# Three edits in three stages of a two-layer language-model tower on one core: earlier turns, summed squares, a mask added by VectorE

## The chip, the cores and the metric

The kernel is one program on one core of a Trainium2 chip. The core has TensorE (PE) for matmuls, VectorE (DVE), ScalarE (ACT) and GpSimd (POOL) for elementwise work, and SyncE (SP), which issues most DMAs. The metric is device time in microseconds. Kernels are compared by the medians of several timed executions. A profile is one further execution, with its own time.

## The reference, cut to what matters

The input is 16 sequences of 512 tokens, width 256. The tower runs five stages one after another over all of it: rotary embedding with attention, a low-rank MLP, a ternary feed-forward net, a state-space layer, and a mixture of two experts with a shared one. The parts that the change touches:

```
# attention, 16 heads of width 16
scores = einsum('bhse,bhte->bhst', Q, K) * scale
scores = where(causal, scores, -1e9)
attn = softmax(scores, axis=-1)

# ternary feed-forward, 256 -> 1024 -> 256
x_norm = x / (sqrt(mean(x*x)) + EPS)       # before each of the two products
h = gelu(x_norm @ ternary(w_up).T)
y = (h / (sqrt(mean(h*h)) + EPS)) @ ternary(w_down).T

# mixture: shared expert plus the one that the gate picks for each token
h = relu(masked @ w1 + b1);  expert_out = h @ w2 + b2
out = routing_output + relu(xf @ sw1 + sb1) @ sw2 + sb2
```

## The kernel before, in words

Each stage is a function with its own semaphores, and each engine runs its own program, written out by hand; engines meet only at semaphores. There is no planner: the order of work is that of the loops below. Every engine takes its instructions strictly in order.

**Attention** (`attention_phase`). A step u is four heads of one sequence, 64 steps in all. A step has ten pieces i = 0 to 9. Each piece fills one PSUM bank with causal blocks of scores: pieces 0 to 3 hold one block row of 512 keys each (`SCORES`), pieces 4 to 7 one of 384 and one of 128, pieces 8 and 9 two of 256. For each block row `scores` issues the product of `q_rows` and `k_rows`, then a second 128x128 product that adds the mask (`mask16`) to the diagonal block (L835). `maximum` on VectorE (L711, L716) takes the negated row maximum of each block row into `neg_max`: one instruction for each of the 12 block rows of pieces 0 to 7, and one for both block rows of piece 8 or 9. When a step's maxima are complete, TensorE turns them (L802, at piece 1 of the step before the one that uses them), ScalarE and VectorE split them into two bf16 rows, and SP carries them through DRAM into two extra rows of `q_rows`. `turned_scores` then computes the transposed scores with the maximum already subtracted; it has mask products of its own (L852). ScalarE exponentiates (L594), and `weigh` multiplies by the values. The scores of step u+2 (`LEAD`) are issued between the turned scores of step u. `ps_s` has three banks (scores wait for `max_done` of three pieces before), `ps_t` two (turned scores wait for `exp_done` of two pieces before). Between pieces stand the projections, turns and outputs of `work_at`.

**Ternary feed-forward** (`ffn_phase`). A step s is one sequence, and k = 0 to 7 are blocks of 128 of the 1024 hidden units. TensorE: `up(k+2)`, four matmuls of 512 columns; `squares(k-1)`; `down(k)`, eight of 256. ScalarE applies Gelu twice to each block, once into `hid` and once, rounded, into `hid_hi`; VectorE subtracts into `hid_lo` (L1538). GpSimd multiplies `hid` by itself into `hid_sq` (L1405), and `squares` adds up each block over the partitions with four products by a column of ones (L1598), which the trace counts as eight. `ps_hid` has two banks, the other buffers four (`RING`). The next sequence is prepared on the way: VectorE takes moments after k=0, GpSimd the `rstd` after its own k=0, VectorE `xn` at k=2, ScalarE the squares of `xn` at k=3 (L1431), GpSimd their root after its k=4, VectorE `xr` at k=5, and TensorE turns it in two parts at k=5 and k=6 (`TURN_AT`) through one bank, `ps_turn`. ScalarE and VectorE take both parts at k=7 (`TAKE_AT`). The first `up` of the next sequence waits for the last of them. `mean_squares` (at k=0 of the next step) and `finish` (at k=2, `FINISH_AT`) scale and store the output.

**Mixture** (`moe_phase`). 33 tiles of 512 tokens: 16 in order through the shared expert, 17 sorted through the chosen one. In tile t, k = 0 to 7: `first` of two blocks ahead (`LOOKAHEAD`), six matmuls of 512; `second` of block k, twelve of 256; at `TURN_AT` = (3, 5) the turn of half of the next tile. ScalarE and VectorE take a turned half two blocks later, that is after their k=5 and k=7. The first product of tile t+1 is issued at k=6 and waits for both halves (`turn_lo`). In tiles 0 to 6 VectorE also takes moments (k=0, 1) and gate scores (k=4 to 7, L2666) of later tiles. For the sorted tiles GpSimd scatters the last output, gathers the partial sums and the next weights, adds the bias and gathers the rows of the tile after next, in this order.

## Time and profile before

| | us |
|---|---|
| median of 3 timed runs | 4486.77 (4486.23 to 4494.52) |
| the profiled execution's own time | 4495.33 |
| its span, first to last instruction | 4493.5 |
| PE busy | 3886.1 (86%) |
| DVE busy | 2584.4 (58%) |
| ACT busy | 1879.3 (42%) |
| POOL busy | 1767.5 (39%) |

Shares of the span are means over five stages with different limits. Attention ends at about 1015 us of the span, the ternary stage runs from about 1471 to 1899, the mixture from about 3560 to the end.

### The profile page before, as it was taken

To read this page: it belongs to the slowest core of one execution; us is meant where nothing else is said; L and a number is where in the kernel's file an instruction comes from. 1 tells how busy PE (TensorE), PEld (TensorE's weight loads), DVE (VectorE), ACT (ScalarE), POOL (GpSimd) and SP (SyncE) were. 2 spreads that over 40 slices of the span, in tenths; PEclk is the share of its full clock that TensorE was granted. 3 is DMA by queue.
4 is the path that set the end of the run, shared out by engine and by line. 5 is a ranking of instruction groups with operands and counts; after the bars stand their busy time and mean duration, and the time that the engine had idled before them with its cause. 6 is when DMAs were issued, how large, how long until landed. Compare 5 with 4: busy or idle time off the path is not lost. (4 is left out here: it accounts for less than half of the span.)

```text
span 4493.5 us, 66199 instructions
## 1 busy us (share of the span) xinstructions
PE 3886.1 (86%) x25535; PEld 3124.1 (70%) x25535; DVE 2584.4 (58%) x5049; ACT 1879.3 (42%) x3254; POOL 1767.5 (39%) x1583
## 2 busy tenths in 40 slices
PE   5799999995775899879989999899999588899998
PEld 5466666664554888757777777777777577788887
DVE  2577777755665556556655556665555555335444
ACT  0355555554554444333323232332323233445554
POOL 4677777611221555411111122111112344616765
PEclk9899999997887899889989999998999799999999
DMA  4455555532222111110000000000000332523442
GB/s 79 93 121 115 115 118 118 122 65 70 64 64 76 38 38 39 37 38 10 10 10 20 10 10 10 10 10 10 20 10 5 112 122 99 59 88 136 144 143 80
DMA packets 191473, 285.41 MB, mean 64 GB/s; under 512 B 24929, under 2 KB 172456, under 8 KB 182456
## 3 DMA queue, kind: packets, MB, share of 16 engines
q1 hardware_dynamic: 173800, 211.84, 18.9%
q0 software_dynamic: 17360, 69.34, 5.0%
q8 instruction: 204, 3.34, 0.3%
q14 instruction: 109, 0.89, 0.1%
HBM read 189.32 MB, written 93.39 MB: 63 GB/s over the span
## 5 line engine op out<-in xcount | busy, mean ns | idle before, releaser
L594 ACT ACTIVATE att_weights<-att_ps_t 128x512 f32<-128x512 f32 x640 | 369.5, 598 | 224.8 <-PE att_ps_t L852 222.3
L711 DVE TENSOR_REDUCE att_neg_max<-att_ps_s 128x1 f32<-128x512 f32 (+2 forms) x768 | 359.7, 505 | 144.5 <-PE att_ps_s L835 144.5
L2629 ACT ACTIVATE moe_hid<-moe_ps_hid,moe_b_col 128x512 f32<-128x512 f32 x264 | 181.7, 688 | 394.8 <-PE moe_ps_hid L85 387.4
L83 PE MATMUL moe_ps_out<-moe_w_hi,moe_hid_hi 128*128 128x256 f32 x1056 | 305.4, 289 | 25.9 <-DVE moe_hid_lo L2744 25.8
L2744 DVE TENSOR_TENSOR moe_hid_lo<-moe_hid,moe_hid_hi 128x512 fp32r<-128x512 f32 x264 | 190.6, 727 | 206.2 <-ACT moe_hid_hi L2632 206.1
L85 PE MATMUL moe_ps_out<-moe_w_hi,moe_hid_lo 128*128 128x256 f32 x1056 | 302.0, 286 | 0.0
L84 PE MATMUL moe_ps_out<-moe_w_lo,moe_hid_hi 128*128 128x256 f32 x1056 | 301.2, 285 | 0.0
L833 PE MATMUL att_ps_s<-att_k_rows,att_q_rows 96*128 96x512 bf16 (+3 forms) x1024 | 273.3, 307 | 19.6 <-DMA att_k_rows<-att_heads 15.7
L83 PE MATMUL moe_ps_hid<-moe_xT_hi,moe_w_hi 128*128 128x512 f32 x528 | 220.3, 417 | 75.5 <-DVE moe_xT_lo L2727 75.5
L850 PE MATMUL att_ps_t<-att_q_rows,att_k_rows 98*128 98x512 bf16 (+3 forms) x1024 | 272.7, 306 | 1.1 <-ACT att_weights L594 1.1
L83 PEld LDWEIGHTS moe_ps_out<-moe_w_hi,moe_hid_hi 128*128 128x128 f32 x1056 | 203.4, 193 | 51.9 <-DVE moe_hid_lo L2744 41.1
L1405 POOL TENSOR_TENSOR ffn_hid_sq<-ffn_hid 128x512 f32<-128x512 f32 x128 | 157.1, 1233 | 182.2 <-ACT ffn_hid_hi L1458 180.0
L1859 POOL TENSOR_TENSOR ssm_a_tri<-ssm_triangles,ssm_a 128x512 f32<-128x512 f32 x128 | 136.5, 1075 | 209.1 <-PE ssm_ps_decay L2217 183.6
L84 PE MATMUL moe_ps_hid<-moe_xT_lo,moe_w_hi 128*128 128x512 f32 x528 | 213.0, 403 | 0.0
L85 PE MATMUL moe_ps_hid<-moe_xT_hi,moe_w_lo 128*128 128x512 f32 x528 | 212.9, 403 | 0.0
L84 PEld LDWEIGHTS moe_ps_out<-moe_w_lo,moe_hid_hi 128*128 128x128 f32 x1056 | 202.7, 192 | 10.0
L1951 ACT ACTIVATE ssm_decay<-ssm_ps_decay 128x512 f32<-128x512 f32 x128 | 74.8, 597 | 308.4 <-PE ssm_ps_y L2239 307.4
L85 PEld LDWEIGHTS moe_ps_out<-moe_w_hi,moe_hid_lo 128*128 128x128 f32 x1056 | 202.3, 192 | 0.0
L835 PE MATMUL att_ps_s<-att_mask,att_ident 128*128 128x128 bf16 x1024 | 196.1, 223 | 0.0
L852 PE MATMUL att_ps_t<-att_ident,att_mask 128*128 128x128 bf16 x1024 | 193.6, 221 | 0.0
L1842 POOL TENSOR_SCALAR ssm_var_eps<-ssm_moments 128x4 f32<-128x4 f32 x16 | 3.6, 227 | 482.7 <-DVE ssm_moments L1981 482.7
L850 PEld LDWEIGHTS att_ps_t<-att_q_rows,att_k_rows 98*128 98x128 bf16 x1024 | 101.1, 99 | 126.7 <-issue 52.8
(383 smaller groups left out, 11957.1 us busy)
## 6 DMA issues: line engine op xcount, KB each, us to landing
att_heads<-att_head_split SPq DMA_DIRECT2D x64, 384.0 KB, 2.5
att_k_rows<-att_heads SPq DMA_DIRECT2D x192, 128.0 KB, 7.1
att_q_rows<-att_heads SPq DMA_DIRECT2D x32, 384.0 KB, 4.5
h<-att_h SPq DMA_DIRECT2D x16, 512.0 KB, 5.7
att_q_rows<-att_heads SPq DMA_DIRECT2D x32, 256.0 KB, 5.4
attended<-att_xb SPq DMA_DIRECT2D x16, 512.0 KB, 3.2
mlp_x<-attended SPq DMA_DIRECT2D x16, 512.0 KB, 6.0
mlp_res<-h SPq DMA_DIRECT2D x16, 512.0 KB, 5.3
```

The costliest lines, as they stand in the source:

```text
L83: pe.matmul(out, w_hi, x_hi, start=first, stop=False, skip_group_check=shared_bank)
L84: pe.matmul(out, w_hi, x_lo, start=False, stop=False, skip_group_check=shared_bank)
L85: return pe.matmul(out, w_lo, x_hi, start=False, stop=last, skip_group_check=shared_bank)
L594: act.activation(weights[:, n % PT_SLOTS, :], ps_t[:, n % BANKS_T, :], ACT.Exp).then_inc(exp_done, 1)
L711: done = dve.tensor_reduce(neg_max[:, u % 3, TT * j + qt:TT * j + qt + 1], bank[:, at:at + (qt + 1) * P], AX_X, ALU.max, negate=True)
L833: pe.matmul(out, q_rows[0:KS, place, qt * P:(qt + 1) * P], k_rows[0:KS, place, 0:(qt + 1) * P], start=True, stop=False, skip_group_check=True)
L835: mm = pe.matmul(out[:, qt * P:(qt + 1) * P], ident16[:, :], mask16[:, :], start=False, stop=True, skip_group_check=True)
L850: pe.matmul(out, k_rows[0:KT, place, kt * P:(kt + 1) * P], q_rows[0:KT, place, kt * P:SEQ], start=True, stop=False, skip_group_check=True)
L852: mm = pe.matmul(out[:, 0:P], mask16[:, :], ident16[:, :], start=False, stop=True, skip_group_check=True)
L1405: pool.tensor_tensor(hid_sq[:, k % RING, :], hid[:, k % RING, :], hid[:, k % RING, :], ALU.mult).then_inc(sq_done.sem, 1)
L2629: act.activation(hid[:, h % RING, :], ps_hid[:, h % RING, :], ACT.Relu, bias=b1_col[:, n % 3, k:k + 1])
L2744: dve.tensor_tensor(hid_lo[:, h % RING, :], hid[:, h % RING, :], hid_hi[:, h % RING, :], ALU.subtract).then_inc(hid_split, 1)
```

## The change

In attention the mask products of `scores` go; VectorE adds a mask `mask_wide` (zeros, and the 128 masked columns last) to each block row and takes its maximum in one `tensor_tensor_reduce`, 16 in a step. The sign is turned later, where the maxima are split. The mask products of `turned_scores` stay. In the ternary stage ScalarE squares each block (its Square is in the table already loaded), the first one straight into an accumulator `sq_acc`, GpSimd adds the other seven, and TensorE sums once per sequence, after `down(0)` of the next. `mean_squares` moves to k=1, `finish` to k=3, GpSimd's `norm` behind its first add (k=1) and `hidden_rms` to k=2. In the mixture `TURN_AT` is (1, 3).

```diff
@@ attention_phase
+        max_cols = sb("max_cols", [P, 3, P])
+        masked, mask_wide = sb("masked", [P, 3, SEQ]), sb("mask_wide", [P, SEQ])
...
-                    act.activation(max_rows[0:4 * TT, s % 2, 0, :], bank_of(w)[0:4 * TT, 0:P], ACT.Copy).then_inc(max_hi, 1)
+                    act.activation(max_rows[0:4 * TT, s % 2, 0, :], bank_of(w)[0:4 * TT, 0:P], ACT.Copy, scale=-1.0).then_inc(max_hi, 1)
...
+            dve.memset(mask_wide[:, 0:SEQ - P], 0.0).then_inc(mask_made, 1)
             dve.wait_ge(consts_in, 16 * CONSTS)
+            dve.tensor_copy(mask_wide[:, SEQ - P:SEQ], mask_in[:, :]).then_inc(mask_made, 1)
...
-                if i < 8:
-                    at = 0
-                    for j, qt in SCORES[i]:
-                        done = dve.tensor_reduce(neg_max[:, u % 3, TT * j + qt:TT * j + qt + 1], bank[:, at:at + (qt + 1) * P],
-                                                 AX_X, ALU.max, negate=True)
-                        at += (qt + 1) * P
-                else:
-                    j = SCORES[i][0][0]
-                    done = dve.tensor_reduce(neg_max[:, u % 3, TT * j + 1:TT * j + 2 + TT:TT], bank.rearrange("p (j c) -> p j c", j=2),
-                                             AX_X, ALU.max, negate=True)
+                at = 0
+                if n >= 3:
+                    dve.wait_ge(max_done, n - 2)
+                for j, qt in SCORES[i]:
+                    size = (qt + 1) * P
+                    done = dve.tensor_tensor_reduce(masked[:, n % 3, at:at + size], bank[:, at:at + size], mask_wide[:, SEQ - size:SEQ], 1.0,
+                                                    -3.0e38, ALU.add, ALU.max, max_cols[:, u % 3, TT * j + qt:TT * j + qt + 1])
+                    at += size
...
-                    pe.matmul(out, q_rows[0:KS, place, qt * P:(qt + 1) * P], k_rows[0:KS, place, 0:(qt + 1) * P],
-                              start=True, stop=False, skip_group_check=True)
-                    mm = pe.matmul(out[:, qt * P:(qt + 1) * P], ident16[:, :], mask16[:, :], start=False, stop=True,
-                                   skip_group_check=True)
+                    mm = pe.matmul(out, q_rows[0:KS, place, qt * P:(qt + 1) * P], k_rows[0:KS, place, 0:(qt + 1) * P],
+                              start=True, stop=True, skip_group_check=True)
@@ ffn_phase
-    FINISH_AT = 2
+    MEAN_AT, FINISH_AT = 1, 3
...
# GpSimd
-                for k in range(K):
-                    wait(pool, hid_act, s, k + 1)
-                    wait(pool, sq_summed, s, k + 1 - RING)
-                    pool.tensor_tensor(hid_sq[:, k % RING, :], hid[:, k % RING, :], hid[:, k % RING, :],
-                                       ALU.mult).then_inc(sq_done.sem, 1)
-                    if k == 0 and not last:
+                for k in range(1, K):
+                    wait(pool, sq_done, s, k + 1)
+                    wait(pool, sq_added, s, k - 1)
+                    pool.tensor_tensor(sq_acc[:, slot, :], sq_acc[:, slot, :], hid_sq[:, (k - 1) % RING, :],
+                                       ALU.add).then_inc(sq_added.sem, 1)
+                    if k == 1 and not last:
                         norm(s + 1)
-                    if k == 1 and not first:
+                    if k == 2 and not first:
                         hidden_rms(s - 1)
...
# ScalarE
+            def square(s, slot, k):
+                wait(act, hid_act, s, k + 1)
+                if k == 0:
+                    wait(act, sq_summed, s, -1)
+                    act.activation(sq_acc[:, slot, :], hid[:, 0, :], ACT.Square).then_inc(sq_done.sem, 1)
+                    return
...
+                act.activation(hid_sq[:, (k - 1) % RING, :], hid[:, k % RING, :], ACT.Square).then_inc(sq_done.sem, 1)
...
                     act.activation(hid_hi[:, k % RING, :], ps_hid[:, k % PS_RING, :], ACT.Gelu).then_inc(hid_act.sem, 1)
+                    square(s, slot, k)
...
# VectorE
-                    if k == 0 and not first:
+                    if k == MEAN_AT and not first:
                         mean_squares(s - 1)
...
# TensorE
-            def squares(s, k):
+            def squares(s, slot):
+                wait(pe, sq_added, s, K - 1)
+                wait(pe, h_ms_done, s, 0)
                 for t in range(TT):
-                    mm = pe.matmul(ps_sq[:, t:t + 1], hid_sq[:, k % RING, t * P:(t + 1) * P], ones[:, 0:1],
-                                   start=(k == 0 and t == 0), stop=(k == K - 1), skip_group_check=True)
+                    mm = pe.matmul(ps_sq[:, t:t + 1], sq_acc[:, slot, t * P:(t + 1) * P], ones[:, 0:1],
+                                   start=(t == 0), stop=True, skip_group_check=True)
...
-                    if k:
-                        squares(s, k - 1)
                     down(s, slot, k)
+                    if k == 0 and not first:
+                        squares(s - 1, 1 - slot)
...
-                squares(s, K - 1)
             over_steps(pe, step)
+            squares(SEQS - 1, (SEQS - 1) % 2)
@@ moe_phase
-    TURN_AT = (3, 5)
+    TURN_AT = (1, 3)
```

## Rows read from the trace of the kernel before

**Rows 1.** Busy time by stretch: length, five engines (instructions), granted clock, DMA.
```profile
138.00:1000.00 862.00, 828.55 (x7644) 545.44 (x7641) 589.56 (x1395) 500.63 (x936) 543.18 (x515) 0.99 0.52 111
1048.00:1428.00 380.00, 287.07 (x1174) 216.39 (x1172) 254.56 (x402) 209.39 (x335) 102.49 (x62) 0.87 0.19 60
1471.00:1890.00 419.00, 396.87 (x2627) 360.63 (x2625) 248.21 (x532) 196.15 (x420) 225.50 (x202) 0.93 0.11 36
3560.00:3815.00 255.00, 208.97 (x1204) 183.49 (x1203) 155.44 (x464) 88.83 (x141) 123.48 (x96) 0.91 0.35 120
3815.00:4492.00 677.00, 610.09 (x3842) 542.11 (x3840) 301.10 (x419) 346.73 (x536) 384.90 (x309) 0.98 0.37 108
```

**Rows 2.** TensorE's instructions in attention, in order of time: start, duration.
```profile
500.60 0.22 PE L835 MATMUL att_ps_s<-att_mask,att_ident 128*128 128x128 bf16 x1
500.66 0.22 PE L833 MATMUL att_ps_s<-att_k_rows,att_q_rows 96*128 96x128 bf16 x1
```

**Rows 3.** VectorE's groups in attention by form: busy us, mean ns, idle before.
```profile
L711 DVE TENSOR_REDUCE att_neg_max<-att_ps_s 128x1 f32<-128x512 f32 x256 | 169.1, 682 | 67.9 <-PE att_ps_s L835 67.9
...
L711 DVE TENSOR_REDUCE att_neg_max<-att_ps_s 128x1 f32<-128x128 f32 x256 | 71.9, 281 | 0.0
...
L676 DVE TENSOR_TENSOR att_v_wide<-att_ps_w,att_vb_all 128x512 f32<-128x512 f32 x32 | 22.1, 692 | 34.6 <-PE att_ps_w L85 34.6
```

**Rows 4.** VectorE in the mixture, in order of time.
```profile
3620.80 0.08 DVE L2666 DVE_READ_ACCUMULATOR2_ANT moe_score<- 128x1 f32 x1
3621.03 0.43 DVE L2666 CUSTOM_DVE_ANT_0 moe_score_work<-moe_xn,moe_gates 128x256 f32<-128x256 f32 x1
3621.38 0.08 DVE L2666 DVE_READ_ACCUMULATOR2_ANT moe_score<- 128x1 f32 x1
3621.38 0.69 DVE L2744 TENSOR_TENSOR moe_hid_lo<-moe_hid,moe_hid_hi 128x512 fp32r<-128x512 f32 x1
```

**Rows 5.** Waits in attention: who waited for whom, us in total, times, longest.
```profile
PE att_ps_w L802 <- DVE att_neg_max L716: 27.4, 14, 13.8
```

**Rows 6.** GpSimd and VectorE in the mixture at the same moment, in order of time.
```profile
3721.36 2.34 POOL L2513 TENSOR_TENSOR moe_pg<-moe_pg,moe_b_sum 128x1024 f32<-128x1024 f32 x1
...
3721.42 2.56 DVE L2666 CUSTOM_DVE_ANT_0 moe_score_work<-moe_xn,moe_gates 128x256 f32<-128x256 f32 x1 [1.05 <-POOL moe_xn L2505]
```

**Rows 7.** TensorE in the ternary stage, in order of time.
```profile
1683.85 0.95 PE L1598 MATMUL ffn_ps_sq<-ffn_ones,ffn_hid_sq 128*128 128x1 f32 x8
1684.66 0.48 PE L1577 MATMUL ffn_ps_hid<-ffn_xT_hi,ffn_w_up 128*128 128x512 f32 x1
```

**Rows 8.** The same sequence on ScalarE, GpSimd and VectorE, in order of time.
```profile
1685.88 0.60 ACT L1456 ACTIVATE ffn_hid<-ffn_ps_hid 128x512 f32<-128x512 f32 x1 [3.06 <-PE ffn_ps_hid L1578]
...
1690.35 1.32 POOL L1386 TENSOR_TENSOR ffn_rstd<-ffn_var_eps,ffn_minus_half 128x4 f32<-128x4 f32 x1
...
1691.71 2.10 DVE L1496 TENSOR_SCALAR ffn_xn<-ffn_x,ffn_moments,ffn_rstd 128x256 f32<-128x256 f32 x4 [0.93 <-POOL ffn_rstd L1386]
...
1698.00 1.32 POOL L1392 TENSOR_TENSOR ffn_x_rms<-ffn_x_ms,ffn_half 128x4 f32<-128x4 f32 x1
...
1700.61 1.93 DVE L1505 TENSOR_SCALAR ffn_xr<-ffn_xn,ffn_x_scale 128x256 f32<-128x256 f32 x4
...
1711.04 0.60 ACT L1456 ACTIVATE ffn_hid<-ffn_ps_hid 128x512 f32<-128x512 f32 x1 [3.06 <-PE ffn_ps_hid L1578]
```

**Rows 9.** GpSimd's squares, one group: busy us, mean ns, idle before.
```profile
L1405 POOL TENSOR_TENSOR ffn_hid_sq<-ffn_hid 128x512 f32<-128x512 f32 x128 | 157.1, 1233 | 182.2 <-ACT ffn_hid_hi L1458 180.0 <-PE ffn_ps_sq L1598 2.1
```

**Rows 10.** Waits in the mixture: first from 3815 on, then from 3560 to 3815.
```profile
PE moe_ps_hid L83 <- DVE moe_xT_lo L2727: 36.7, 25, 2.3
...
PE moe_ps_hid L83 <- DVE moe_xT_lo L2727: 37.4, 7, 7.1
```

**Rows 11.** The mixture's sorted tiles, TensorE and GpSimd, in order of time.
```profile
4218.36 0.50 PE L83 MATMUL moe_ps_hid<-moe_xT_hi,moe_w_hi 128*128 128x512 f32 x1 [1.41 <-DVE moe_xT_lo L2727]
...
4220.90 1.00 POOL L2521 DMA_INDIRECT moe_xg<-moe_xn_rows,moe_token  x1 [0.30 <-issue]
```

28 lines of the change are left out of this document (14 added, 14 removed).

## The prediction

> **What bounds the kernel now.** I read the busy time by stretch first, because the three edits lie in three stages. In attention's steady part TensorE is busy 828.55 of 862 us at a granted clock of 0.99, VectorE only 589.56; in the ternary stage 396.87 of 419; in the mixture 610.09 of 677, and 208.97 of 255 in its early tiles [rows 1]. So TensorE bounds all three, and a matmul taken off it is worth its issue time, unless a chain through the other engines is as long. Then the waits: in the mixture TensorE itself stands still for the halves of the next tile, 36.7 us in 25 waits and 37.4 in 7 [rows 10]. Last the rows in order of time, for the price of each instruction and for the length of the chains.
>
> **Mixture.** The move issues each half two blocks sooner; nothing is added. In a late tile TensorE turns the second half at k=5, and the copy, the subtraction and the wait for them end at 4218.36, after 1.41 us idle [rows 11]. Moved, both halves are split after k=3 and k=5, and the first product of the next tile at k=6 finds them ready: the 36.7 us go, and with the matmul's fill behind each of 25 restarts (about 0.15, an estimate) 40. What could be late next is the gather of those rows. GpSimd issues the last of four at 4220.90 [rows 11]; 1.0 for it and some 3.7 to land (an estimate from this stage's indirect transfers) give 4225.6. The turn, in its new place, comes four `first` and four `second` after 4216.8. A block step is about 2.9 (tile period 26.0: 677 us hold 25 to 26 tiles [rows 1]), so it comes at about 4228.5: 3 us of slack. SP's loads of the plain tiles lie a whole tile ahead. On ScalarE the copy at k=3 now stands ahead of a weight chunk, at k=4 it has none, so it catches up. In the early tiles VectorE is itself near the limit (moments, 16 gate scores, 155.44 of 255 busy [rows 1]), and the score that met GpSimd's bias took 2.56 us instead of 0.43 [rows 4, 6]. There I expect a quarter of the 37.4 to come back as waits for `hid_lo`: 28 saved. The clock there is 0.91 against 0.98 later [rows 1]; it falls after those long stops, and on 209 us of matmuls the difference is 209 x 0.07 = 15 us, of which I take half, 7. Mixture: 40 + 28 + 7 = 75. Bounds: 37 (only the short waits) to 92 (40 + 37 + 15).
>
> **Attention.** Removed: 16 mask matmuls a step, 1024 in all. Their issue time is the distance between two starts, 500.60 to 500.66, so 0.06 each [rows 2]: 61 us. On the other side stands VectorE. A maximum over 512 takes 682 ns, over 128 281 [rows 3]: 1.04 ns a column, so about 0.6 us from start to start for 512. The new instruction is seen in the mixture at 256 columns: 0.43, its accumulator read starts 0.35 after it, and the subtraction that follows starts with that read (3621.38), so the read holds up nothing that doesn't wait for it [rows 4]. By column that is 0.62 for 512, 0.48, 0.22 and 0.35 for the others: 4 x (0.62 + 0.48 + 0.22 + 0.35) = 6.7 us a step, against 6.3 for the 14 reductions. VectorE's other work is 589.56 less the maxima, about 2.8 a step; 9.5 of a step of 13.5 (862 / 64): no bound. Its reading of the mask from SBUF doesn't change this: a VectorE instruction with one input in PSUM and one in SBUF, of the same 512 columns, has mean 692 and so no stretched ones [rows 3], while GpSimd is busy 543 of 862 us [rows 1]. The Trainium skill, SBUF - State Buffer, "Who interferes with whom", says the same more sharply: two SBUF inputs collide with a GpSimd instruction that reads SBUF, one does not. The row of 2.56 us, with two SBUF inputs against a GpSimd addition of 2.34 [rows 6], agrees. Had the scores been copied to SBUF first, the rule would speak against this edit. What is given back: the turn of the maxima waits for VectorE, 27.4 us in 14 waits, 13.8 of it at the start, so one of about 1.1 in most sequences, in the step after the moments [rows 5]. The last piece is now two instructions and TensorE arrives 0.3 to 0.4 sooner: +0.6 there, and 0.2 in the step after the second moments, 16 x 0.8 = 12 us. ScalarE's loop over two banks is nearly as long as two pieces now: 4 us. Attention: 61 - 12 - 4 = 45. The sign in `max_rows` and the few instructions of the setup cost nothing that shows. Bounds: 0 (VectorE becomes the limit, below) to 61.
>
> **Ternary stage.** Removed from TensorE: seven of eight sums a sequence. One takes from 1683.85 to 1684.66, 0.81 [rows 7]: 5.7 a sequence, 91 in all. Added: eight squares of 0.6 on ScalarE, on the price of its Gelu [rows 8]. Seven adds replace eight multiplications of 1.0 to 1.2 on GpSimd [rows 9]. TensorE then needs eight times 1.87 (0.93 for `up`, 0.94 for `down`), 0.8 for the sum and 0.9 for the turns, 16.7. But a chain is longer. From the start of a sequence's first `up` (it lies 1.24 before the Gelu at 1685.88, and the next sequence comes 25.16 later [rows 8]): second Gelu pair 3.9, its square 4.6, first add 5.7, `rstd` 7.6 (0.54 + 1.32), `xn` 9.7; four squares of `xn` on ScalarE to 10.6, Gelu and square of k=4 to 12.2, add 13.3, root of `x` 15.2, `xr` 18.4 (1.0 + 0.2 + 1.93), turn 19.0, copy and subtraction 20.5, second turn with the same 22.4. So 22.4 instead of 25.2, and TensorE stops several times on the way, first at k=3 and k=4 behind `xn` and `finish`, then before the turn for 2 us, hidden today. The mean period today is 419 / 16 = 26.2, 1.0 above the undisturbed 25.2, at a clock of 0.93 [rows 1]. The MLP, where TensorE is busy 287 of 380 us, was granted 0.87 [rows 1], and TensorE after the change is at 16.7 of 22.4, the same share. That adds at most 16.7 x 0.15 = 2.5; half of it lies on the chain: 23.7. Saved: 15 x (26.2 - 23.7) + 5.7 in the last sequence, which prepares none, less 1 for the longer tail = 42. Bounds: 0 (period kept) to 91.
> The Trainium skill, TensorE: Matmul & The Clock Gate, "What's actually happening", says that the gate sets the clock by how busy the engine has recently been. By it the removed sums were also what kept the clock up: it speaks against this edit, and its price is the second rival.
>
> **Sum.** 75 + 45 + 42 = 162. The profiled execution took 4495.33 (span 4493.5 and 1.8 around), so it would be 4333; against the median of 4486.77 I predict 4325. The likeliest case's own range is 4290 to 4360.
>
> **Rivals.**
> 1. The accumulator read is not free between two of the new instructions: with a wait for it, start to start is 0.23 more (3620.80 to 3621.03) [rows 4]. In the kernel before that gap goes with an explicit wait, which the change doesn't have inside a piece; the subtraction starting at once speaks against it. If it holds, 16 x 0.23 = 3.7 a step, 13.2 on VectorE, as long as the step: attention gains nothing, 4325 + 45 = 4370.
> 2. The clock and ScalarE take the ternary stage's gain: ScalarE at 16 Gelus, 8 squares and the rest comes to 18 of the period, each square delays the next Gelu, and at half clock the three `up` at the head of the chain cost 3 more. Period 26: saved 6 instead of 42, 4361.
> 3. Slower than before: the new instruction is blocked by GpSimd even with one input in PSUM, and waits for its read. At 256 columns the mean would go from 0.35 to 0.35 + 0.23 + 0.15 (that of the mixture's scores lies so far above their usual 0.43 with the few that were blocked, an estimate); 16 of mean width 320 make 12.8, with 2.8 of other work 15.6 a step. Attention then takes 64 x (15.6 - 13.5) = 134 more, and 75 + 42 no longer cover it: 4504. It decides from 15.3 a step on. Against it: the mean of 692 [rows 3].
> 4. More than forecast: nothing comes back in the early tiles and the clock stays up in the ternary stage: 4275.
>
> **How the numbers follow.** Forecast 0.58, rival 1 0.14, rival 2 0.15, rival 3 0.02, rival 4 0.08, and 0.03 for the rest. The range reaches both middle rivals and the better case: 4270 to 4395. 0.2% is 9 us, what can be told from no change here; every case but rival 3 is far beyond it. Faster 0.96, same 0.01, slower 0.03.
>
> **What would show it.** The mixture's waits for `moe_xT_lo` gone, its late tiles at 24.4 instead of 26.0 us, no wait for the gathered rows. In attention a mean below 0.75 us for the 512-column instruction, steps of 12.8, the wait at the turn of the maxima near 26 to 40 us. In the ternary stage periods of 23 to 24.5, TensorE waiting for `xr` before its turn, 16 groups of sums in place of 128, a clock near 0.87. The prediction is wrong if VectorE is busy nearly all of an attention step, or if the ternary period stays at 26.

## The result and the profile after

| | before | after |
|---|---|---|
| median of 4 executions, us | 4489.35 (4486.23 to 4494.52) | 4362.33 (4355.72 to 4368.77) |
| profiled execution, us | 4495.33 | 4358.27 |
| its span, us | 4493.5 | 4356.4 |
| granted clock over the span | 0.923 | 0.925 |

The ratio is 0.9716, 95% interval 0.9696 to 0.9736: 127 us faster, where 162 were forecast. 4362 lies inside the range (4270 to 4395) and 2 us above the likeliest case's own range (4290 to 4360).

The place of the gain comes from the first instruction of each stage in the two traces (first Gelu or decay of the stage; for the end, the span):

| stretch | before, us | after, us | saved | forecast |
|---|---|---|---|---|
| start to the MLP's first block (attention) | 1053.1 | 1031.3 | 21.8 | 45 |
| to the ternary stage's first block (MLP) | 418.1 | 416.3 | 1.8 | 0 |
| to the first decay (ternary stage) | 531.4 | 514.2 | 17.2 | 42 |
| to the mixture's first block (state-space stage) | 1559.2 | 1555.4 | 3.8 | 0 |
| to the end (mixture) | 931.7 | 839.2 | 92.5 | 75 |

So three terms missed, two down and one up, and the sum hides part of it: that 4362 lies in the range is partly luck. The table is of two single executions and adds up to 137 us, where the medians differ by 127; a stretch that an edit leaves alone differs by up to 5 us from trace to trace (attention before ends at 1053.1, 1047.8 and 1048.9 in three of them). The kernel after, busy time by stretch, with the columns of [rows 1]:

```profile
140.00:983.00 843.00, 787.42 (x6664) 486.30 (x6665) 599.63 (x2509) 496.23 (x937) 542.17 (x513) 0.97 0.53 113
1448.00:1852.00 404.00, 319.85 (x1760) 262.84 (x1760) 295.03 (x533) 274.29 (x549) 228.44 (x186) 0.92 0.11 37
3517.00:3731.00 214.00, 200.21 (x1229) 176.42 (x1228) 157.66 (x462) 90.92 (x145) 120.77 (x94) 0.98 0.42 143
3731.00:4356.00 625.00, 593.54 (x3814) 533.15 (x3812) 310.59 (x416) 342.88 (x533) 385.04 (x309) 0.99 0.39 117
```

Read them against [rows 1]. In attention the clock fell from 0.99 to 0.97, and TensorE is busy a smaller share. In the ternary stage nobody is busy all the time: TensorE 320 of 404, VectorE 295, ScalarE 274. A chain decides there. VectorE ran 533 instructions in 295 us, where before 532 took 248. In the mixture the clock rose, 0.91 to 0.98 in the first eight tiles.

**Attention after.** VectorE's groups by form answer [rows 3]:

```profile
L717 DVE CUSTOM_DVE_ANT_0 att_masked<-att_ps_s,att_mask_wide 128x512 f32<-128x512 f32 x245 | 162.9, 683 | 36.4 <-issue 23.5 <-PE att_ps_s L835 9.3
...
L717 DVE CUSTOM_DVE_ANT_0 att_masked<-att_ps_s,att_mask_wide 128x256 f32<-128x256 f32 x248 | 91.4, 416 | 18.9 <-PE att_ps_s L835 18.9
L717 DVE CUSTOM_DVE_ANT_0 att_masked<-att_ps_s,att_mask_wide 128x128 f32<-128x128 f32 x248 | 71.0, 286 | 0.0
```

The new instruction, a sum of PSUM and SBUF with its maximum, costs 683 ns where the reduction cost 682, and 286 where it cost 281: it is neither held up by GpSimd (busy 542 of 843 us) nor by its accumulator read. The waits of the same stretch answer [rows 5]:

```profile
PE att_ps_w L804 <- DVE att_max_cols L717: 45.4, 14, 14.0
...
DVE att_stats L653 <- POOL att_h L457: 37.0, 14, 16.1
```

The second row had this counterpart in the kernel before; the prediction has no row of it:

```profile
DVE att_stats L649 <- POOL att_h L456: 25.0, 14, 16.4
```

Both have one long wait at the start. Without it the 13 others grew from 0.66 to 1.61 us each. One of them in order of time, with what follows it:

```profile
484.25 1.27 POOL L457 TENSOR_TENSOR att_h<-att_rope_work 128x512 f32<-128x512 f32 x1
...
485.56 1.41 DVE L653 BATCH_NORM_STATS2 att_stats<-att_h 128x6 f32<-128x256 f32 x4 [1.61 <-POOL att_h L457]
...
487.29 0.39 DVE L717 CUSTOM_DVE_ANT_0 att_masked<-att_ps_s,att_mask_wide 128x256 f32<-128x256 f32 x1
...
488.18 0.30 PE L804 MATMUL att_ps_w<-att_ident,att_max_cols 128*128 128x128 f32 x1 [2.42 <-DVE att_max_cols L717]
488.32 0.38 PE L850 MATMUL att_ps_t<-att_q_rows,att_k_rows 98*128 98x512 bf16 x1
...
489.88 0.61 PE L850 MATMUL att_ps_t<-att_q_rows,att_k_rows 98*128 98x512 bf16 x1
```

VectorE stands still 1.61 us for GpSimd's second half of the rotation, spends 1.7 us on the moments, and only then takes the last masked maxima of the step. TensorE, which wants to turn these maxima, has stopped for 2.42 us. Just behind the stop its clock falls to the lower level: the same matmul of 512 columns takes 0.38 us at 488.32 and 0.61 at 489.88.

That happens behind ten of the thirteen stops of 2.42 us. Here is the step behind a stop without it and behind the one above, from one turn of the maxima to the next (columns as in [rows 1]):

```profile
435.68:447.40 11.72, 11.72 (x97) 6.97 (x98) 9.33 (x44) 8.08 (x16) 9.97 (x10) 1.00 0.27 81
488.18:501.50 13.32, 13.32 (x97) 7.67 (x98) 9.41 (x44) 8.29 (x15) 9.96 (x10) 0.87 0.22 69
```

The same 97 matmuls take 1.6 us more, so ten such steps cost 16 us. In the kernel before, the thirteen stops are 1.05 us long, and the granted clock is 1.00 from 200 to 990 us: none of them brought it down.

**The ternary stage after.** Two starts of a sequence, the first Gelu of each:

```profile
1653.46 0.60 ACT L1468 ACTIVATE ffn_hid<-ffn_ps_hid 128x512 f32<-128x512 f32 x1 [2.01 <-PE ffn_ps_hid L1591]
...
1679.90 0.60 ACT L1468 ACTIVATE ffn_hid<-ffn_ps_hid 128x512 f32<-128x512 f32 x1 [2.02 <-PE ffn_ps_hid L1591]
```

This period is 26.4 us; every other one is 24.8, and the mean of all 15 is 25.78 (1447.61 to 1834.37). Before, it was 26.88 by the same count (1471.25 to 1874.41). What TensorE waits for in the stage, where before only `hid_lo` cost more than 4 us (18.5 us in 14 waits):

```profile
PE ffn_ps_out L1600 <- DVE ffn_hid_lo L1551: 35.0, 45, 2.0
PE ffn_ps_turn L1579 <- DVE ffn_xr L1518: 28.7, 15, 4.4
```

Both waits are for VectorE. Here is what VectorE was doing ahead of one of the turns, with GpSimd beside it:

```profile
1669.10 2.70 POOL L1407 TENSOR_TENSOR ffn_sq_acc<-ffn_sq_acc,ffn_hid_sq 128x512 f32<-128x512 f32 x2
...
1669.16 1.26 DVE L1513 TENSOR_SCALAR ffn_x_rms_eps<-ffn_x_rms 128x4 f32<-128x4 f32 x1 [0.93 <-POOL ffn_x_rms L1394]
...
1670.66 3.08 DVE L1518 TENSOR_SCALAR ffn_xr<-ffn_xn,ffn_x_scale 128x256 f32<-128x256 f32 x4
```

An addition to 4 numbers a partition takes 1.26 us. It was issued 0.06 us behind GpSimd's addition of squares and ends when the first of the two does. The four multiplications behind it run into the next one and take 3.08 us.

**The mixture after.** The waits for `moe_xT_lo` of [rows 10] (36.7 and 37.4 us) are gone; behind the stage's first product one kind of wait is left on TensorE:

```profile
PE moe_ps_out L83 <- DVE moe_hid_lo L2756: 31.1, 39, 3.4
```

Late tiles follow each other in 24.3 us (26.0 before), here 4219.84 to 4244.13:

```profile
4219.84 0.69 ACT L2641 ACTIVATE moe_hid<-moe_ps_hid,moe_b_col 128x512 f32<-128x512 f32 x1 [1.56 <-PE moe_ps_hid L85]
...
4244.13 0.69 ACT L2641 ACTIVATE moe_hid<-moe_ps_hid,moe_b_col 128x512 f32<-128x512 f32 x1 [1.56 <-PE moe_ps_hid L85]
```

The first eight tiles took 259.1 us before and take 213.6.

### The profile page after: what moved, and what is told of

It is laid out like the page before. It is cut to its first block and busy times, and to the rows that moved or that the text cites. A ratio compares the mean times of both kernels' runs of the same rounds, so it can differ in the third digit from the quotient of the medians.

```text
span 4356.4 us, 64250 instructions
## 1 busy us (share of the span) xinstructions
PE 3731.9 (86%) x23551; PEld 2939.9 (67%) x23615; DVE 2655.0 (61%) x6203; ACT 1950.6 (45%) x3382; POOL 1772.2 (41%) x1567
## 5 line engine op out<-in xcount | busy, mean ns | idle before, releaser
L717 DVE CUSTOM_DVE_ANT_0 att_masked<-att_ps_s,att_mask_wide 128x512 f32<-128x512 f32 (+3 forms) x1024 | 453.3, 484 | 137.0 <-PE att_ps_s L835 109.8
L83 PE MATMUL moe_ps_out<-moe_w_hi,moe_hid_hi 128*128 128x256 f32 x1056 | 302.9, 287 | 31.1 <-DVE moe_hid_lo L2756 31.1
L2756 DVE TENSOR_TENSOR moe_hid_lo<-moe_hid,moe_hid_hi 128x512 fp32r<-128x512 f32 x264 | 202.7, 773 | 181.7 <-ACT moe_hid_hi L2644 178.2
L835 PE MATMUL att_ps_s<-att_k_rows,att_q_rows 96*128 96x512 bf16 (+3 forms) x1024 | 255.1, 311 | 18.8 <-DMA att_k_rows<-att_heads 15.4
L1407 POOL TENSOR_TENSOR ffn_sq_acc<-ffn_sq_acc,ffn_hid_sq 128x512 f32<-128x512 f32 x112 | 158.2, 1412 | 180.0 <-ACT ffn_hid_sq L1462 177.3
L2644 ACT ACTIVATE moe_hid_hi<-moe_ps_hid,moe_b_col 128x512 fp32r<-128x512 f32 x264 | 180.9, 685 | 0.0
## 6 DMA issues: line engine op xcount, KB each, us to landing
att_k_rows<-att_heads SPq DMA_DIRECT2D x192, 128.0 KB
```

The lines of the kernel that those rows point to most:

```text
L83: pe.matmul(out, w_hi, x_hi, start=first, stop=False, skip_group_check=shared_bank)
L717: done = dve.tensor_tensor_reduce(masked[:, n % 3, at:at + size], bank[:, at:at + size], mask_wide[:, SEQ - size:SEQ], 1.0, -3.0e38, ALU.a ...
L835: mm = pe.matmul(out, q_rows[0:KS, place, qt * P:(qt + 1) * P], k_rows[0:KS, place, 0:(qt + 1) * P], start=True, stop=True, skip_group_che ...
L1407: pool.tensor_tensor(sq_acc[:, slot, :], sq_acc[:, slot, :], hid_sq[:, (k - 1) % RING, :], ALU.add).then_inc(sq_added.sem, 1)
L2644: act.activation(hid_hi[:, h % RING, :], ps_hid[:, h % RING, :], ACT.Relu, bias=b1_col[:, n % 3, k:k + 1]).then_inc(hid_act, 1)
L2756: dve.tensor_tensor(hid_lo[:, h % RING, :], hid[:, h % RING, :], hid_hi[:, h % RING, :], ALU.subtract).then_inc(hid_split, 1)
```

## The experiments

Each was timed beside the kernel before, which had medians of 4487 to 4491 us in these runs. An edit is made to the changed kernel unless it says that it is made to the one before.

### Each part alone

Kernel before with the mixture's `TURN_AT = (1, 3)` alone:

> The kernel before with only the mixture's turning steps moved from (3, 5) to (1, 3). If the parts don't touch each other, the mixture's stretch loses what it lost in the joined kernel: from the first hidden product of the mixture to the end 931.7 us before and 839.2 us after, so 92 us, and the time goes from 4489 to about 4397 (4390 to 4405). Rival: part of the 92 comes from elsewhere (the state of TensorE's clock that the shorter stages before it leave, or the place of the gathers against their loads); then this kernel's mixture loses nearer to the 75 forecast, 4414. The attention and the ternary stretch must stay as they were.

Measured: 4396.65 us, ratio 0.9793 (0.9777 to 0.9809), 94.6 us. The mixture's stretch takes 838.8 us, as in the joined kernel (839.2), after an attention and a ternary stage that the edit leaves alone (the MLP begins at 1047.8). The first theory holds: the 92 us belong to the turning steps.

Kernel before with attention's part alone:

> The kernel before with only attention's mask moved from TensorE to VectorE. In the joined kernel the second MLP-like stage begins 21.8 us earlier than before (1031.3 against 1053.1). Theory: the part's own worth is that, so about 4467 (4460 to 4475), with the wait at the turn of the maxima at about 45 us in 14 waits where it was 27, and a granted clock of 0.98 where it was 1.00. Rival: the attention of the joined kernel was disturbed by something else than its own change, and alone the part is worth the 45 us of the forecast: 4444.

Measured: 4469.44 us, ratio 0.9955 (0.9941 to 0.9969), 21.8 us. The MLP begins at 1030.5. The rival's 45 us are out.

Kernel before with the ternary stage's part alone:

> The kernel before with only the ternary stage's squares changed. Joined, the ternary stage took 17 to 18 us less (531.4 us to 514.2 us from its first hidden product to the next stage's first decay). Theory: alone the same, about 4472 (4465 to 4478). Rival: it is worth the forecast 42, 4447, and lost the rest to its neighbours. The sum of the three parts alone should then be 127 us with the first theory, and more with the rivals.

Measured: 4471.08 us, ratio 0.9953 (0.9937 to 0.9970), 20.2 us; the stage's stretch is 16.9 us shorter in the trace. The product of the three ratios is 0.9703, the joined kernel's 0.9716 with an interval that holds it. The parts add up, so each miss of the forecast is within its own part.

### Attention: the stop at the turn of the maxima

```diff
-                    if s + 2 < SEQS and (sub, i) == (0, 8):
+                    if s + 2 < SEQS and (sub, i) == (1, 2):
                         moments_of(s + 2)
-                    if s + 2 < SEQS and (sub, i) == (1, 7):
+                    if s + 2 < SEQS and (sub, i) == (2, 2):
                         moments2_of(s + 2)
```

> The changed kernel, with VectorE's moments of the rotated rows taken four pieces later (after piece 2 of the second step of a sequence instead of after piece 8 of the first) and the second moments after piece 2 of the third step instead of piece 7 of the second. Theory: attention's missing gain is the turn of the maxima, which once per sequence waits until VectorE, held by GpSimd's second half of the rotation (16.1 us of waiting in 14 sequences) and by 2.2 us of moments, has done its last two maxima; TensorE waits 45.4 us there, and its clock falls to the lower level behind the longest of these stops. With the moments later the 45 us fall under 12, the granted clock of attention goes back to 0.99 or 1.00, and attention ends 35 to 50 us sooner: 4362 to about 4320 (4310 to 4330). Rival: VectorE is late there by its own 35 extra microseconds of masked maxima, and whatever stands between them is only where the wait shows; then the wait moves behind the new places of the moments, and the time stays within 10 us of 4362.

Measured: 4317.70 us (4312.74 to 4321.68), ratio 0.9615 (0.9599 to 0.9631). By the ratios against before this is 1.0% or 45 us under the changed kernel. What TensorE waits for in attention (138 to 940 us), the three longest:

```profile
PE att_ps_w L83 <- DVE att_oT_lo L699: 12.7, 15, 0.9
PE att_ps_s L835 <- DVE att_max_cols L717: 7.7, 1, 7.7
PE att_ps_s L835 <- issue: 6.7, 1, 6.7
```

The thirteen stops of 2.42 us at the turn of the maxima are gone (the long one at the start, 14.0 us, stands at other places, as the 7.7 and the 6.7 above). The clock is 0.99, where the changed kernel has 0.97:

```profile
140.00:940.00 800.00, 769.92 (x6630) 476.31 (x6629) 592.01 (x2504) 487.63 (x930) 538.86 (x512) 0.99 0.56 119
```

The last product with the values (L868) comes at 945.7 instead of 986.4, 40.7 us sooner. That can be added up: 31.4 of waits in thirteen sequences (45.4 - 14.0) and 16 of the clock behind them, less 6.5 by which the waits for `oT_lo` grew (6.2 in the changed kernel, 12.7 here). The theory is confirmed in time and place. (The 16.1 us that it gives for the waits for the rotation are the longest of 14; together they are 37.0.) VectorE has the same instructions here, so it was never the bound: it was late at one place in a sequence.

The same edit in the kernel before:

> The kernel before with only the two calls of the moments moved later, as in the kernel in which this took the changed one from 4362 to 4318. Theory: the stop at the turn of the maxima was in the kernel before as well, 27.4 us in 14 waits, and it goes here too: 4491 to about 4462 (4457 to 4470). The mask's own worth without the stop is then this kernel's attention less that of the changed kernel with the moments later: if the last row of attention's products comes near 973, the difference to 945.5 is 28 us, clearly more than the 21.8 that the mask alone brought. Rival: in the kernel before the stop costs nothing that can be had back, as VectorE is late at other places there; the time stays within 8 us of 4491, and the mask's own worth is then above 50 us.

Measured: 4472.62 us (4465.96 to 4486.24), ratio 0.9963 (0.9944 to 0.9983): 18.5 us, about two thirds of the 29 expected. The last product with the values comes at 987.4, where the kernel before had 1005.1. That gives a small table of its time, in us:

| | mask by TensorE | mask by VectorE | the mask is worth |
|---|---|---|---|
| moments early | 1005.1 | 986.4 | 18.7 |
| moments late | 987.4 | 945.7 | 41.7 |
| the late moments are worth | 17.7 | 40.7 | |

Other traces with the same attention have 1001.9 and 1002.1 for the 1005.1, 983.2 to 988.2 for the 986.4, and 947.0 for the 945.7, so an entry holds to some 3 us. The same stop costs 17.7 us before and 40.7 after. Neither the theory's 28 nor the rival's 50 for the mask's own worth is met; the table gives 41.7.

### The ternary stage: what GpSimd's additions cost

First their place in GpSimd's order:

```diff
                 for k in range(1, K):
+                    if k == 1 and not last:
+                        norm(s + 1)
+                    if k == 4 and not last:
+                        rms(s + 1)
                     wait(pool, sq_done, s, k + 1)
...
-                    if k == 1 and not last:
-                        norm(s + 1)
...
-                    if k == 4 and not last:
-                        rms(s + 1)
```

> The changed kernel; in the ternary stage GpSimd does the norm of the next sequence ahead of the first addition of squares and the root of its mean square ahead of the fourth, instead of behind them. Theory: the period of 25.2 us is the chain over norm, squares, root and turn, and GpSimd's additions of 1.3 us stand in it: rstd is now done at 1660.33 of a sequence that starts at 1652.23 and could be at 1658.8, and the root could start when the squares of x are in (1664.1) and not at 1667.16. VectorE's waits for rstd (14.3 us) and x_rms (14.3 us) and TensorE's for xr (28.7 us) then all but go: 15 periods shorter by 1.2 to 2.4 us, 4362 less 18 to 36 us: about 4335. Rival: the period is set by ScalarE and VectorE in their loop with TensorE over the hidden blocks (Gelu pair, square, split), which GpSimd only crosses; then TensorE waits as much, for other names, and the time falls by under 8 us.

Measured: 4338.97 us, ratio 0.9665 (0.9647 to 0.9684), 23 us under the changed kernel. The mean period is 24.36. That is in the lower part of the theory's 18 to 36. TensorE's waits for `xr` fell from 28.7 to 11.7 us, but those for `hid_lo` rose from 35.0 to 44.8:

```profile
PE ffn_ps_out L1600 <- DVE ffn_hid_lo L1551: 44.8, 30, 1.9
PE ffn_ps_turn L1579 <- DVE ffn_xr L1518: 11.7, 9, 2.2
```

The order is part of the price, and something that the order doesn't touch is left. So the additions themselves were made small:

```diff
-  pool.tensor_tensor(sq_acc[:, slot, :], sq_acc[:, slot, :], hid_sq[:, (k - 1) % RING, :],
+  pool.tensor_tensor(sq_acc[:, slot, 0:8], sq_acc[:, slot, 0:8], hid_sq[:, (k - 1) % RING, 0:8],
                     ALU.add)
```

> The changed kernel with the seven additions of squares in the ternary stage on 8 of their 512 columns (most of the sum of squares is left out; all waits and counts stay). Prices GpSimd's additions: their time in the chain and what they hold up on VectorE, whose instructions of two SBUF inputs take 1.73 to 1.90 us beside one instead of 0.68. Theory: the additions cost the period about what the forecast missed, 1.5 us, and more: 4362 to 4325 to 4340. Rival: GpSimd's work lies beside the period; the time stays within 8 us of 4362.

Measured: 4290.10 us, ratio 0.9560 (0.9535 to 0.9586): 72 us, two to three times what the theory gave, at a mean period of 21.54. (The longest split beside an addition takes 1.77 us in the trace of the changed kernel, not 1.90.) This takes away two things at once, GpSimd's time and what it does to VectorE. The next kernel gives the time back without the data:

```diff
+  pool.tensor_tensor(spent[:, :], half[:, :], half[:, :], ALU.pow)
   pool.tensor_tensor(sq_acc[:, slot, 0:8], sq_acc[:, slot, 0:8], hid_sq[:, (k - 1) % RING, 0:8],
                      ALU.add)
```

> The changed kernel with each addition of squares of the ternary stage on 8 of 512 columns (the sum of squares is mostly left out), and ahead of it a power of 128x4 numbers that nobody reads. The power took 1.37 us on GpSimd and the small addition 0.37, so GpSimd is busy at each of the seven places at least as long as with the full addition (1.41), but hardly moves data. It separates the two prices of the full additions: their time in GpSimd's order, and what they hold up on VectorE. Theory (VectorE is held up while GpSimd adds): hid_lo has mean 0.69 us as with the small additions, TensorE's waits for it stay near 0, and of the 72 us that the small additions won most remains: the time is 4290 to 4325. Rival (the time in GpSimd's order is what counts): the period goes back to that of the full additions, 25 us and more, and the time to 4355 to 4370.

Measured: 4303.15 us, ratio 0.9591 (0.9572 to 0.9610). Power and small addition have means of 1161 and 357 ns, together 1.52 us against 1.41 for the full addition, so GpSimd's order is as long as in the changed kernel. The period is 21.99. Of the 72 us, 13 are GpSimd's time and 59 are what the full additions do to others; by the stage's own stretch in the traces (514.2, 453.7 and 446.5 us) it is 7 and 60. VectorE's splits show it; their group in the kernel before, in the changed one and in that with the power, the last two with the group of `xr` (busy us, mean ns, idle before):

```profile
L1538 DVE TENSOR_TENSOR ffn_hid_lo<-ffn_hid,ffn_hid_hi 128x512 fp32r<-128x512 f32 x127 | 93.7, 765 | 106.1 <-ACT ffn_hid_hi L1458 106.0
```

```profile
L1551 DVE TENSOR_TENSOR ffn_hid_lo<-ffn_hid,ffn_hid_hi 128x512 fp32r<-128x512 f32 x128 | 112.3, 896 | 47.1 <-ACT ffn_hid_hi L1470 47.0
...
L1518 DVE TENSOR_SCALAR ffn_xr<-ffn_xn,ffn_x_scale 128x256 f32<-128x256 f32 x60 | 38.3, 696 | 0.5
```

```profile
L1553 DVE TENSOR_TENSOR ffn_hid_lo<-ffn_hid,ffn_hid_hi 128x512 fp32r<-128x512 f32 x128 | 86.3, 684 | 51.7 <-ACT ffn_hid_hi L1472 50.4
...
L1520 DVE TENSOR_SCALAR ffn_xr<-ffn_xn,ffn_x_scale 128x256 f32<-128x256 f32 x60 | 17.1, 349 | 0.5
```

A split has mean 765, 896 and 684 ns; an `xr` takes 696 ns beside additions and 349 beside powers. By stretch, the kernel with the power, columns as in [rows 1]:

```profile
1454.00:1800.00 346.00, 293.30 (x1774) 242.74 (x1773) 201.80 (x533) 272.27 (x549) 224.71 (x299) 0.99 0.14 43
```

The same 533 instructions on VectorE take 201.80 us, where they took 295.03 in the changed kernel and 248.21 (532) in the one before [rows 1]. So GpSimd held VectorE up by 46 us before and by 93 after. The Trainium skill, SBUF - State Buffer, "Who interferes with whom", has a rule for this: VectorE with two SBUF inputs contends with a GpSimd instruction that reads SBUF, and `tensor_scalar` can take the shared pair too; whoever issues first makes the other wait for the whole instruction. The trace agrees with the waiting, 1.26 us for the 128x4 `x_rms_eps` against 0.16 in the next kernel. The 128x4 instruction has a single SBUF input, so it is the rule's second half that it would fall under. Which port it is no run here shows.

That points to the place for the additions: on VectorE itself, where they can hold up nobody but VectorE.

```diff
 # GpSimd, step(): the loop over k is left out, these stay
+                if not last:
+                    norm(s + 1)
+                if not first:
+                    hidden_rms(s - 1)
+                if not last:
+                    rms(s + 1)
 # VectorE, step(), at the end of each k
+                    if k:
+                        wait(dve, sq_done, s, k + 1)
+                        wait(dve, sq_added, s, k - 1)
+                        dve.tensor_tensor(sq_acc[:, slot, :], sq_acc[:, slot, :], hid_sq[:, (k - 1) % RING, :],
+                                          ALU.add).then_inc(sq_added.sem, 1)
```

> The changed kernel with the seven additions of squares of the ternary stage done by VectorE, at the end of each of its block steps, and GpSimd left with the small instructions. VectorE gets 7 x 0.69 = 4.8 us a sequence more and loses what held it up; with the small additions it was busy about 13 us of a period of 21.5. Theory: the additions move no one if GpSimd isn't in them; the period is 21.5 to 22.7, the time 4295 to 4310. Rival: VectorE's 4.8 us land in front of its splits and its xn and xr, and the period is 24 or more: 4330 to 4345, no better than GpSimd with its order changed.

Measured: 4287.58 us (4282.42 to 4290.23), ratio 0.9555 (0.9537 to 0.9573): somewhat better than expected, 75 us by the difference of medians from the changed kernel (72 by the ratios). The period is 21.2 in nearly all of the 15. The stretch by busy time, and then, in order of time, the same two instructions as in the collision above:

```profile
1454.00:1785.00 331.00, 286.98 (x1756) 241.34 (x1756) 262.65 (x643) 267.44 (x548) 64.16 (x75) 1.00 0.14 45
```

```profile
1657.02 0.16 DVE L1507 TENSOR_SCALAR ffn_x_rms_eps<-ffn_x_rms 128x4 f32<-128x4 f32 x1
...
1657.43 1.14 DVE L1512 TENSOR_SCALAR ffn_xr<-ffn_xn,ffn_x_scale 128x256 f32<-128x256 f32 x4
```

VectorE runs 643 instructions in 262.65 us, 110 more than in the changed kernel and in 32 us less. The clock is 1.00.

### The mixture: how far the turns had to move

`TURN_AT = (2, 4)`, one step instead of two:

> The changed kernel with the mixture's turning steps at (2, 4) instead of (1, 3), one block step of 2.9 us later. The late tiles stood still for about 1.4 us each in the kernel before (steps (3, 5)); one step hides that. The seven long stops of the early tiles were 5.3 us each; one step leaves some 2.4 of each, 17 us, and the clock that falls behind them, some 5 more. Theory: late tiles as in the changed kernel, early tiles slower, 4362 to about 4380 (4372 to 4388). Rival: the early tiles needed no more than one step either (the long stops were one episode that fed the next), and the time stays within 5 us of 4362.

Measured: 4367.62 us (4364.82 to 4376.32), ratio 0.9738 (0.9717 to 0.9759), 5.3 us above the changed kernel, with intervals that overlap: far from the theory's 4380 and at the edge of the rival's 5 us. The first eight tiles take 213.2 us, the late ones 24.4. TensorE's waits behind the stage's first product:

```profile
PE moe_ps_out L83 <- DVE moe_hid_lo L2756: 29.4, 35, 4.6
PE moe_ps_hid L83 <- DVE moe_xT_lo L2739: 0.9, 2, 0.6
```

Why one step is enough for stops of 5.3 us (37.4 in 7) shows in the kernel before, at the last block of an early tile (the first row is one of the four scores between two splits):

```profile
3585.50 2.60 DVE L2666 CUSTOM_DVE_ANT_0 moe_score_work<-moe_xn,moe_gates 128x256 f32<-128x256 f32 x1
...
3589.76 0.69 DVE L2744 TENSOR_TENSOR moe_hid_lo<-moe_hid,moe_hid_hi 128x512 fp32r<-128x512 f32 x1
3590.36 0.69 DVE L2727 TENSOR_TENSOR moe_xT_lo<-moe_ps_turn,moe_xT_hi 128x512 fp32r<-128x512 f32 x1
...
3591.11 0.79 PE L83 MATMUL moe_ps_hid<-moe_xT_hi,moe_w_hi 128*128 128x512 f32 x1 [3.67 <-DVE moe_xT_lo L2727]
```

VectorE took the subtraction of the turn only behind a batch of gate scores (3585.50 to 3589.76, one of them held up to 2.60 us) and behind the block's split. One step sooner, the subtraction stands ahead of that batch. The stop was one place in VectorE's order, not a distance to be bought by the step.

`TURN_AT = (0, 2)`, one step further:

> The changed kernel with the mixture's turning steps at (0, 2), one block step of 2.9 us sooner still. The last gather for a tile is issued at 4077.02 where the turn of that tile comes near 4084.6, and a gather lands 3.1 us (median) after its issue: about 4 us of room. Theory: one step uses most of the room, TensorE waits nowhere for the gathered rows, nothing is won either: within 5 us of 4362. Rival: some gathers land later than that (4.1 us at the most in the stretch read) or are issued late, and TensorE then stops at the turn: 0.5 us in each of 25 tiles and a restart, 4375 to 4385.

Measured: 4360.56 us, ratio 0.9716 (0.9695 to 0.9736), the changed kernel's own. TensorE waits for no gathered row; all it waits for behind the stage's first product is

```profile
PE moe_ps_out L83 <- DVE moe_hid_lo L2756: 29.1, 36, 4.7
```

### Both corrections together

The additions by VectorE and the late moments:

> The changed kernel with both: the additions by VectorE, and attention's moments four pieces later. The two lie in different stages. Theory: the gains add up, 44.6 us of the moments and what the additions by VectorE bring: about 4255 if those alone give 4300. Rival: the stages between see the changed clock or loads and give some back, 4265 to 4275.

Measured: 4253.90 us (4249.64 to 4257.34), ratio 0.9481 (0.9463 to 0.9499). The median of the changed kernel is 108 us above it, that of the kernel before in the same runs 233. The gains add up but for some 11 us: 45 and 75 less than 4362 would be 4243. By the stage table of its trace, attention and the ternary stage are worth what they were alone (the MLP begins at 993.0, 992.5 with the late moments alone; the ternary stretch is 441.5 us, 441.3 with the additions by VectorE alone). The mixture takes 846.7 us, where it took 838.6: two of its tiles take 30.6 and 26.3 us instead of 24.3. In the first TensorE stands still 3.6 us in seven places for nothing that the profile shows, in the second it waits 1.67 us for a gathered row. Why, is open; the rival's 4265 to 4275 is out.

## Why the prediction came out as it did

**Mixture, 75 forecast, 92.5 measured.** The mechanism was right: waits for `moe_xT_lo` gone, late tiles 24.3 us (24.4 forecast), no wait for the gathered rows. The room of the gather was 4 us where 3 were forecast: the last one is issued at 4077.02 and a gather lands in 3.1 us at the median, the turn comes at 4084.58.

```profile
4077.02 1.00 POOL L2533 DMA_INDIRECT moe_xg<-moe_xn_rows,moe_token  x1 [0.30 <-issue]
...
4084.58 0.60 PE L2799 MATMUL moe_ps_turn<-moe_ident,moe_xg 128*128 128x128 f32 x4
```

Two terms were too small. The quarter of the early waits that I let come back as waits for `hid_lo` was 9.4 us; it was 5.3 (25.8 to 31.1). Larger is the clock, of which I had taken 7, half of the 15 that the two granted clocks gave. The groups of TensorE over the whole stage, before and after:

```profile
L83 PE MATMUL moe_ps_out<-moe_w_hi,moe_hid_hi 128*128 128x256 f32 x1056 | 305.4, 289 | 25.9 <-DVE moe_hid_lo L2744 25.8
...
L83 PE MATMUL moe_ps_hid<-moe_xT_hi,moe_w_hi 128*128 128x512 f32 x528 | 220.3, 417 | 75.5 <-DVE moe_xT_lo L2727 75.5
```

```profile
L83 PE MATMUL moe_ps_out<-moe_w_hi,moe_hid_hi 128*128 128x256 f32 x1056 | 302.9, 287 | 31.1 <-DVE moe_hid_lo L2756 31.1
...
L83 PE MATMUL moe_ps_hid<-moe_xT_hi,moe_w_hi 128*128 128x512 f32 x528 | 215.0, 407 | 1.4 <-DVE moe_xT_lo L2739 1.4
```

The three matmuls of the first product became 10, 7 and 7 ns shorter in 528 pieces each, those of the second 2, 3 and 2 in 1056: 12.7 + 7.4 = 20 us. With 74.1 - 5.3 = 69 of waits that is 89 of the 92.5. The bound of 92 in the prediction was met, but with other terms: it had all of the waits and 15 for the clock. The reason that I gave for the early stops was thin: I took them as a distance, and they were a batch of scores in VectorE's order, as VectorE's rows ahead of one stop show.

**Attention, 45 forecast, 21.8 measured (18.7 at its last product).** The instruction was priced right (683 ns, no accumulator wait), and VectorE is no bound. The step that failed is "what is given back": 12 us for the turn of the maxima. The stop there went from 17.7 to 40.7 us of the time, 23 more. I priced the length of VectorE's last piece, and did not follow the wait back to what stood ahead of it. VectorE was held by GpSimd, whose way from the last head's split to the rotated rows is made of its own instructions, 13.29 us before (481.19 to 494.48) and 13.31 after (472.21 to 485.52), while TensorE's steps got shorter: 0.95 us more of waiting in each of 13 sequences. On TensorE the stop grew from 1.05 to 2.42 us, 17.8 us in thirteen. The clock that falls behind it was not in the sum at all: 16 us. Less the 6.5 us that came back as waits for `oT_lo` that makes 27, against the table's 23, whose entries hold to some 3 us. So two of the signs missed: the wait at the turn is 45.4 us (26 to 40 forecast) and a step takes 13.4 us (12.8 forecast, 13.6 before). The other miss is the 61 - 4 = 57 for the removed matmuls without that stop: 41.7. TensorE's waits for `oT_lo` ahead of the output projection are the part of it that I can name, 12.7 us in 15 waits with the late moments; in the kernel before with late moments they were 0.8 us in 1, up to the last product. Why they grew is open. The rest, some 3 us, is no more than traces of the same attention differ by; the 4 us for ScalarE's loop over two banks no run shows.

**Ternary stage, 42 forecast, 17.2 measured.** TensorE stops at the places named, 16 groups of sums stand in place of 128 (15.3 us in all, 128.0 before), and it waits for `xr` ahead of the turn. The period is 25.78 where 23 to 24.5 were to be the sign. The chain was 22.4 us in the prediction, and 21.99 in the kernel in which GpSimd is busy as long but moves no data; that the two are so near is luck. The 22.4 holds `xn` at 2.10, `x_rms_eps` at 1.0 and `xr` at 1.93, prices of a sequence in which multiplications held them up (four `xr` take 1.14 in 13 of the 16 sequences before). Not held up they take 1.38, 0.17 and 1.14, so the same chain without hold-ups would be 20.1, and its other steps are some 2 us too short. The step that failed is the pricing of "seven adds replace eight multiplications": I took them as equal for the others. They are not. A multiplication of `hid` by itself took 1.23 us in the mean, and an addition of two tiles takes 1.41; and the additions fall beside `x_rms_eps`, `xr` and the splits in the chain, many of which then wait for the end of an addition. VectorE's hold-ups doubled, 46 to 93 us. The prediction weighed exactly this mechanism in attention, where it does nothing, with [rows 6] beside it, and passed over it in the stage where VectorE's splits have two SBUF inputs. Its short form of the rule, that an instruction with one SBUF input does not collide, also leaves out `tensor_scalar`: `x_rms_eps` has one, and takes 1.26 us. The signs stood in its own rows: [rows 8] has 2.10 us for four `xn`, which take 1.38 with the additions on VectorE.

A second slip is in the count. The period before was taken as 419 / 16 = 26.2, though the last sequence is shorter than the rest; the 15 full periods have a mean of 26.88. The saving for the real periods is 15 x (26.88 - 25.78) = 16.5.

**The clock in the ternary stage.** The rival said that the removed sums had kept the clock up. It is granted 0.92 after and 0.93 before, so the edit alone changed next to nothing, and the 0.87 of the forecast, for which it had 1.3 us a period, did not come; with the hold-ups gone it is 0.99 to 1.00, though the sums are gone there too. By the rule of the Trainium skill, TensorE: Matmul & The Clock Gate, "What's actually happening", the clock follows how busy the engine has recently been. The trace agrees: with the stops taken away the clock is at 1.00. That the sums were what kept the clock up is not borne out: without them and with the stops gone it is higher than before.

**The rivals.** Rival 1 (the read is not free) and rival 3 (the masked maximum is blocked) are out by the 683 ns. Rival 2 gave the ternary stage a period of 26, and 25.8 was measured, so its number is nearer than the forecast's (and its total of 4361 is the measured one only because the misses of the other stages cancel), but not for its reasons: neither the clock at 0.92 nor ScalarE, which has as many instructions at the period of 21.2 as at 25.8. Rival 4 had the mixture nearly right (5.3 us of the waits came back), and the clock of the ternary stage stayed up as it says, but not its total of 4275.

## What to carry to other kernels

A wait that is kept must be followed back to its own start: if that start is a chain on another engine that the change leaves as long as it was, time taken off the fast engine comes back there as waiting (here 0.95 us in each sequence), and the clock may fall behind the longer stop. Price a two-input elementwise operation on GpSimd by what VectorE runs beside it, and test it by putting an operation of the same duration and no data in its place; here the hold-up cost 59 us and the work 13. And when a stop lies in an engine's order, read the instructions ahead of it before asking by how many steps to move it.

## What the runs showed of the hardware

- An instruction of VectorE on 128x4 numbers took 1.24 to 1.27 us in all 15 sequences when it was issued beside a GpSimd addition of 128x512, 1.00 beside a multiplication, and 0.16 or 0.17 when GpSimd was idle.
- A GpSimd power on 128x4 has a mean of 1.16 us (1.0 to 2.4), not much less than the 1.41 of an addition on 128x512, and holds up no split: the splits in that kernel have mean 684 ns and take 0.69 us at the most.
- VectorE's masked maximum with one input in PSUM and one in SBUF runs at the reduction's price (683 and 682 ns for 512 columns) beside a GpSimd that is busy 64% of the time.
- Behind a stop of 2.42 us in attention the first matmul of 512 columns still took 0.38 us (at 488.32); the one at 489.88 took 0.61. The clock fell in the work behind the stop. It fell behind ten of thirteen stops of 2.42 us, and behind none of thirteen of 1.05 us.
